# One load order on one queue, a warm-up in pieces, a new step list, and the own logits' copy on VectorE

### What is the reference?

```python
x = x + xattn0(_layernorm(x), ctx)   # 8 heads of 64, windowed softmax, Wq Wk Wv Wo bo
x = x + ffn0(_layernorm(x))          # 8 groups of tokens, each with its own W1 b1 W2 b2, linear
x = x + xattn1(_layernorm(x), ctx)   # 16 heads of 16, sigmoid scores, Wq Wk Wv Wo
x = x + ffn1(_layernorm(x))          # soft mixture of 8 experts x 128 slots:
    logits   = einsum('bsd,etd->bset', rms_norm(x), rms_norm(slots))
    dispatch = softmax(logits, axis=1)              # over the 1024 tokens
    h        = gelu(einsum('bsd,bset->betd', rms_norm(x), dispatch) @ w1)
    combine  = softmax(logits over the 1024 slots)
    out      = combine @ (h @ w2)
```

### What was edited?

1. The loads of `wk0s`, `wv0s`, `wo0s` and `bo_s` move from ScalarE's queue to SyncE's, into the one list. The order there was b2, x.0, pack, w.0.0, q0, w.0.1, x.1, w.1.0, x.3, w.0.2, x.2, w.1.3, w.0.3, slot, kv1, ... and is now pack, k0, v0, w.0.0, q0, x.0, w.0.1, o0, bo, x.1, x.2, w.0.2, b2, w.0.3, w.1.1, kv1, w.1.0, slot, x.3, ...
2. The warm-up is six pieces of four matmuls in place of one of twelve. TensorE's order was warm, keys, fuse.0.0, values, xT.A.0, heads_k, fuse.0.1, heads_v, scores.0, and is now warm.0 to warm.4, keys, values, fuse.0.0, warm.5, heads_k, fuse.0.1, xT.A.0, heads_v, scores.0.
3. The rest of the list is new too: for TensorE steps move by a few places up to its end (for example combine.0 goes from behind own_sumT to behind expert.2.0).
4. The copy of the own tokens' logits out of PSUM (`own_l`, 128x256, once for each of 8 tiles) moves from ScalarE, between the exponential and its scaling, to VectorE, behind the reciprocal.

```diff
-WARM_UP = 12
+WARM_UP = 4
...
-keys_out stats.A.0 warm keys rstd.A.0 aggr.A.0 normed.A.0 xT_out.A.0 fuse.0.0 rstd.A.1 stats.A.1 values_out ld_b2 aggr.A.1
...
+bias keys_out ld_pack warm.0 warm.1 warm.2 warm.3 warm.4 keys stats.A.0 aggr.A.0 rstd.A.0 values_out rstd.A.1 ld_k0 values
+fuse.0.0 normed.A.0 heads_k_out warm.5 xT_out.A.0 stats.A.1 aggr.A.1 heads_k heads_v_lo heads_v_out fuse.0.1 xT.A.0 heads_v
...
+            def load_k0():
+                sp.dma_start(wk0s[:, :], wk0).then_inc(in_k0, 16)
+
+            def load_v0():
+                sp.dma_start(wv0s[:, :], wv0).then_inc(in_v0, 16)
+
+            def load_o0():
+                sp.dma_start(wo0s[:, :], wo0).then_inc(in_o0, 16)
+
+            def load_bo():
+                sp.dma_start(bo_s[:, :], bo.to_broadcast([P, D])).then_inc(in_bo, 16)
+
...
             a_ = nc.scalar
-            for dst, src, there in ((wk0s, wk0, in_k0), (wv0s, wv0, in_v0), (wo0s, wo0, in_o0)):
-                act.dma_start(dst[:, :], src).then_inc(there, 16)
-            act.dma_start(bo_s[:, :], bo.to_broadcast([P, D])).then_inc(in_bo, 16)
...
                               accum_out=sc["zcol"][:, m:m + 1]).then_inc(l_exp, 1)
-                copy(own_l[:, m * GT:(m + 1) * GT], pair(("L", m))[:, 0:GT], l_own)
                 act.wait_ge(l_rec, m + 1)
...
             def bias():
+                dve.wait_ge(in_pack, 16)
                 dve.wait_ge(consts, 5)
...
                 v_.reciprocal(sc["rcol"][:, m:m + 1], sc["zcol"][:, m:m + 1]).then_inc(l_rec, 1)
+                v_.tensor_copy(own_l[:, m * GT:(m + 1) * GT], pair(("L", m))[:, 0:GT]).then_inc(l_own, 1)
...
-            def warm():
-
-                pe_.wait_ge(consts, 1)
+            def warm(turn):
+
+                if turn == 0:
+                    pe_.wait_ge(consts, 1)
                 for _ in range(WARM_UP):
                     mm(bank[7][:, 0:P], ones[:, :], ones[:, :], start=True, stop=True, skip_group_check=True)
```

More of the change, by code:

```diff
@@ L50 @@
 ORDER = """
-keys_out stats.A.0 warm keys rstd.A.0 aggr.A.0 normed.A.0 xT_out.A.0 fuse.0.0 rstd.A.1 stats.A.1 values_out ld_b2 aggr.A.1
-rstd.A.2 heads_k_out normed.A.1 stats.A.2 heads_v_out scores_max.0 values aggr.A.2 xT.A.0 heads_v_lo heads_k scores_out.0
-ld_x.0 fuse.0.1 heads_v scores.0 bias rstd.A.3 xT_out.A.1 ld_pack stats.A.3 softmax.0 xT.A.1 fuse.0.2 ld_w.0.0 xT.Z.0
-softmax_sum.0 ld_q0 xT_out.Z.0 scores.1 softmax_rec.0 squares.0 ld_w.0.1 fuse.0.3 probsT.0 normed.A.2 softmax_out.0 l1_keys
@@ L55 @@
[L55 to L82, removed]
@@ L83 @@
-ld_w.2.3 expert.3.2 expert.3.3 finish ld_w.2.0 combine.2 combine.3 ld_w.3.1
+bias keys_out ld_pack warm.0 warm.1 warm.2 warm.3 warm.4 keys stats.A.0 aggr.A.0 rstd.A.0 values_out rstd.A.1 ld_k0 values
+fuse.0.0 normed.A.0 heads_k_out warm.5 xT_out.A.0 stats.A.1 aggr.A.1 heads_k heads_v_lo heads_v_out fuse.0.1 xT.A.0 heads_v
+rstd.A.2 scores_max.0 ld_v0 normed.A.1 stats.A.2 scores.0 fuse.0.2 xT.A.1 scores_out.0 xT.Z.0 fuse.0.3 scores.1 probsT.0
+xT.A.2 rstd.A.3 aggr.A.2 xT_out.A.1 softmax_sum.0 softmax_rec.0 softmax.0 softmax_out.0 normed.A.2 csplit.0 scores_max.1
@@ new lines @@
+rstd.B.0 l1_keys scores_out.1 xT_out.Z.0 fuse.1.0 xT_out.A.2 probsT_out.0 attend.0 scores.2 l1_keys_out l1_values fuse.1.1
+softmax_sum.1 softmax.1 stats.A.3 aggr.A.3 ld_w.0.0 probsT.1 se_scale squares.0 fuse.1.2 ld_q0 squares.1 ld_x.0 attend_out.0
+attend.1 softmax_rec.1 xT.A.3 softmax_out.1 scores_max.2 stats.B.0 xT.Z.1 rstd.B.1 aggr.B.0 ld_w.0.1 probsT_out.1 ld_o0
+normed.A.3 normed.B.0 ld_bo l1_values_out xT.B.0 xT_out.A.3 scores_out.2 xT_out.Z.1 fuse.1.3 xT_out.B.0 ffn.0 softmax.2
+softmax_sum.2 attend_out.1 csplit.1 se.0 probsT.2 scores.3 fuse.2.0 attend.2 rstd.C.0 softmax_rec.2 softmax_out.2 wqo_lo
@@ new lines @@
+stats.B.1 se_out.0 fuse.2.1 ffn_out.0 se.1 scores_max.3 probsT_out.2 aggr.B.1 scores_out.3 xT.B.1 stats.C.0 softmax_sum.3
+aggr.C.0 fuse.2.2 normed.B.1 ffn.1 attend_out.2 wqo softmax.3 softmax_rec.3 ld_x.1 fuse.2.3 xT.C.0 xT_out.B.1 probsT.3 xT.Z.2
+ld_x.2 normed.C.0 se_out.1 rstd.B.2 ffn_out.1 stats.B.2 softmax_out.3 se.2 stats.C.1 fuse.3.0 aggr.B.2 aggr.C.1 attend.3
+csplit.2 probsT_out.3 normed.B.2 query.0 xT_out.C.0 xT.B.2 xT.C.1 fuse.3.1 se.3 xT_out.Z.2 ffn.2 sig.0.0 query.1 xT.Z.3
+sig.0.1 se_out.2 fuse.3.2 normed.C.1 xT_out.B.2 fuse.3.3 attend_out.3 val.0.0 query_out.0 se_out.3 rstd.C.1 xT_out.C.1
@@ new lines @@
+val.0.1 sig.1.0 xT.C.2 ffn_out.2 stats.B.3 sig_out.0.0 xT.B.3 stats.C.2 aggr.B.3 sig_out.0.1 xT_out.Z.3 sig_out.0.2 proj.0
+aggr.C.2 normed.C.2 rstd.C.2 normed.B.3 query.2 query_out.1 sig.1.1 sig_out.0.3 ffn.3 val_out.0.1 xT_out.C.2 ld_w.0.2
+sig_out.1.0 proj_out.0 val.1.0 val.1.1 xT_out.B.3 csplit.3 sig_out.1.1 sig.2.0 stats.D.0 query_out.2 sig_out.1.2 ld_b2 proj.1
+aggr.D.0 ffn_out.3 xT.C.3 stats.C.3 aggr.C.3 rstd.B.3 rstd.D.0 sig_out.1.3 val_out.1.1 sig_out.2.0 normed.C.3 rstd.C.3 xT.D.0
+sig.2.1 normed.D.0 proj_out.1 query.3 sig_out.2.1 rstd.D.1 val.2.0 xT_out.C.3 sig_out.2.2 sig_out.2.3 stats.D.1 val.2.1
@@ new lines @@
+ld_w.0.3 normed_out.D.0 aggr.D.1 sig.3.0 proj.2 query_out.3 val_out.2.1 normed.D.1 xT_out.D.0 proj_out.2 stats.D.2 ld_w.1.1
+sig.3.1 sig_out.3.0 xT.D.1 ld_kv1 sig_out.3.1 rstd.D.2 sig_out.3.2 sig_out.3.3 aggr.D.2 normed_out.D.1 val.3.0 val.3.1
+ld_w.1.0 L_part.0.0 val_out.3.1 xT_out.D.1 normed_out.D.2 normed.D.2 proj_out.3 stats.D.3 proj.3 aggr.D.3 L_part.1.0 rstd.D.3
+xT_out.D.2 ld_slot ld_x.3 normed.D.3 xT.D.2 xT_out.D.3 ld_w.1.2 w2.0 normed_out.D.3 L_part.0.1 L_out.0 L_out.1 L_part.2.0
+xT.D.3 L_part.1.1 ld_w.3.1 L_part.0.2 L_out.2 L_part.0.3 T_out.0 T_out.1 L_part.1.2 L_part.2.1 L_out.3 L_out.4 L_part.2.2
@@ new lines @@
+L_out.5 ld_w.1.3 T_out.2 L_part.1.3 L_part.2.3 T.0 L.3 T.1 T_out.3 L.4 L.5 L_out.6 w1.0 T.2 S.0 T_out.4 w2.1 T.3 L.6 ld_w.2.0
+T_out.5 T.4 T.5 w2.2 S_out.0 S.1 L.7 T.6 w1.1 S.2 w1.2 w1.3 hidden.0.0 ld_w.2.3 S_out.1 L_out.7 w2.3 hidden.0.1
+hidden_out.0.0 hidden_out.0.1 ld_qo T.7 hidden.0.2 S_out.2 T_out.6 own_sum hidden_out.0.2 hidden_out.0.3 hidden.0.3
+hidden.1.0 hidden.1.1 expert.0.0 own_top hidden_out.1.0 expert.0.1 hidden_out.1.1 expert.0.2 hidden.1.2 expert.0.3 ld_w.2.1
+hidden_out.1.2 expert_out.0.3 own_topT hidden.1.3 hidden.2.0 spread own_topT_out expert.1.0 T_out.7 hidden_out.1.3
@@ new lines @@
+hidden_out.2.0 expert.1.1 ld_w.3.0 expert.1.2 expert.1.3 hidden.2.1 spread_out.0 spread_out.1 ld_w.2.2 S.3 hidden_out.2.1
+own_split.0 S_out.3 ld_w.3.2 hidden.2.2 hidden_out.2.2 hidden.2.3 hidden.3.0 ld_w.3.3 expert_out.1.3 own_split.1 expert.2.0
+hidden_out.2.3 combine.0 expert.2.1 expert.2.2 expert.2.3 own_sumT hidden.3.1 own_sumT_out expert_out.2.3 hidden.3.2
+expert.3.0 hidden_out.3.0 expert.3.1 hidden.3.3 hidden_out.3.1 expert.3.2 combine.1 hidden_out.3.2 hidden_out.3.3
+expert_out.3.3 expert.3.3 combine.2 finish combine.3
@@ L345, in load_slot @@
                 sp.dma_start(slot_s[:, :], slot).then_inc(in_slot, 16)
-            steps = {"ld_pack": load_pack, "ld_q0": load_q0, "ld_x": load_x, "ld_w": load_w, "ld_b2": load_b2, "ld_kv1": load_kv1, "ld_qo": load_qo, "ld_slot": load_slot}
+            steps = {"ld_pack": load_pack, "ld_k0": load_k0, "ld_v0": load_v0, "ld_o0": load_o0, "ld_bo": load_bo, "ld_q0": load_q0, "ld_x": load_x, "ld_w": load_w, "ld_b2": load_b2, "ld_kv1": load_kv1, "ld_qo": load_qo, "ld_slot": load_slot}
             for name, *which in STEPS:
```

### What did one profiled run look like?

How to read it: one execution, slowest core, us unless ns; L and a number is a source line. 1 busy time by engine, 2 the same in 40 slices (tenths; PEclk the granted TensorE clock), 3 DMA queues, 4 the chain that set the end, 5 groups by cost and what they waited for, 6 DMA issues and landing times.

```text
span 228.2 us, 4062 instructions; the slowest of 8 cores (224.5 to 228.2 us)
## 1 busy us (share of the span) xinstructions
PE 211.6 (93%) x1640; PEld 191.7 (84%) x1640; DVE 126.5 (55%) x270; ACT 99.1 (43%) x173; POOL 42.7 (19%) x55
## 2 busy tenths in 40 slices
PE   8049999999999999989979999999999999999994
PEld 8048878889987797977678969999999999999994
DVE  0030586957787534778563455438774794471502
ACT  2000334533454333446526779977464175343200
POOL 4010132392430003033530020122000007100000
PEclk9755999999999999999997999999999999999999
DMA  6999933998000000050040000000000000000001
GB/s 193 201 274 331 336 134 111 256 306 342 5 0 0 3 0 4 0 187 0 0 169 17 0 0 3 0 0 4 0 0 3 0 3 0 0 4 0 3 0 46
DMA packets 4772, 16.74 MB, mean 73 GB/s; under 512 B 529, under 2 KB 913, under 8 KB 4370
## 3 DMA queue, kind: packets, MB, share of 16 engines
q1 hardware_dynamic: 4178, 14.79, 20.4%
q10 hardware_dynamic: 576, 1.70, 2.8%
HBM read 16.23 MB, written 0.26 MB: 72 GB/s over the span
## 4 chain that ended last, share of the span: by engine, by line
PE 83%; DMA 5%; DVE 5%; ACT 3%; issue 1%; POOL 1%; SPq 0%; DVEq 0%; POOLq 0%
PE psum L285 18%; PE psum L287 17%; PE psum L286 17%; PE psum L995 13%; DMA pack<-in_packed 5%; PE psum L858 3%; PE psum L884 3%; PE psum L1042 2%; PE psum L1108 2%; PE psum L872 2%; PE psum L1058 1%; ACT ef L530 1%; DVE o_lo L594 1%; PE psum L911 1%; PE psum L953 1%
## 5 line engine op out<-in xcount | busy, mean ns | idle before, releaser
L995 PE MATMUL psum<-w12r 128*128 128x256 f32 x128 | 32.3, 399 | 0.0
L995 PEld LDWEIGHTS psum<-w12r 128*128 128x128 f32 x128 | 24.3, 199 | 3.5 <-issue 0.4
L560 ACT ACTIVATE hf<-psum 128x512 f32<-128x512 f32 x16 | 9.5, 596 | 23.4 <-PE psum L287 20.3
L285 PE MATMUL psum<-w_lo,h_hi 128*128 128x256 f32 x64 | 18.4, 287 | 0.0
L604 DVE BATCH_NORM_STATS2 small<-xs 128x6 f32<-128x256 f32 x32 | 11.9, 415 | 11.6 <-DMA xs<-in_x 11.3
L285 PE MATMUL psum<-e_lo,xn_hi 128*128 128x256 f32 x64 | 18.3, 287 | 0.0
L285 PE MATMUL psum<-slT_lo,w_hi 128*128 128x256 f32 x64 | 18.2, 284 | 0.0
L287 PE MATMUL psum<-slT_hi,w_hi 128*128 128x256 f32 x64 | 18.1, 283 | 0.0
L286 PE MATMUL psum<-e_hi,xn_lo 128*128 128x256 f32 x64 | 18.1, 283 | 0.0
L286 PE MATMUL psum<-slT_hi,w_lo 128*128 128x256 f32 x64 | 18.1, 283 | 0.0
L287 PE MATMUL psum<-w_hi,h_hi 128*128 128x256 f32 x64 | 18.1, 283 | 0.0
(11 more groups left out here) (202 smaller groups left out, 599.1 us busy)
## 6 DMA issues: line engine op xcount, KB each, us to landing
w12r<-in_fw SPq DMA_DIRECT2D x16, 512.0 KB, 13.9
w_f<-in_w SPq DMA_DIRECT2D x2, 1024.0 KB, 5.7
xs<-in_x SPq DMA_DIRECT2D x4, 256.0 KB, 13.7
slot_s<-in_slot SPq DMA_DIRECT2D x1, 1024.0 KB, 18.5
wk0s<-in_wk ACTq DMA_DIRECT2D x1, 512.0 KB, 3.4
wv0s<-in_wv ACTq DMA_DIRECT2D x1, 512.0 KB, 5.7
wo0s<-in_wo ACTq DMA_DIRECT2D x1, 512.0 KB, 8.0
wq0s<-in_wq0T SPq DMA_DIRECT2D x1, 512.0 KB, 12.9
```

Of the source, the lines that this page charges most:

```text
L285: nc.tensor.matmul(outp, lhs[0], rhs[1], start=start, stop=False, skip_group_check=True)
L560: a_.activation(hf[j % 2][:, :], bank[4 + j % 2], ACT.Gelu).then_inc(g_act, 1)
L995: last = mm(bank[5][:, m * D:(m + 1) * D], w12r[g % WBUFS][:, w1c + m * P:w1c + (m + 1) * P], w12r[g % WBUFS][:, w2c:w2c + D], start=c == ...
```

### How fast was the old version?

| quantity | value |
|---|---|
| time, median of 3 runs | 230.4 us (228.86 to 231.8) |
| time of the profiled execution | 230.08 us |
| its span, slowest core (core 2) | 228.2 us |
| spans of the 8 cores | 224.5 to 228.2 us |
| mean granted TensorE clock of the cores | 0.961 (core 2) to 0.977 (core 1) |
| TensorE busy | 211.6 us (93%) |
| VectorE busy | 126.5 us (55%) |
| ScalarE busy | 99.1 us (43%) |
| GpSimd busy | 42.7 us (19%) |
| bytes loaded and stored by DMA | 16.74 MB |
| sizes of the first loads | pack 354 KB, wk0s, wv0s, wq0s, wo0s and one part of w12r 512 KB each, xs 256 KB a group |

### Faster or slower?

Faster: a run takes 3.2% less time than it did.

The changed kernel takes 222.89 us (median of 4 runs, 222.12 to 224.12) beside 230.42 us before: ratio 0.968, 95% interval 0.9604 to 0.9756, so 7.5 us or 3.2% faster. The spans of its eight cores are 216.9 to 221.1 us, where they were 224.5 to 228.2 us.

A forecast was written before the change was run, and what follows sets the result against it. The prediction took TensorE, busy for 93% of the span, as the bound. Hole (8.74 us) and half clock (3.4 us) less warm-up (5.05 us) left 7.1 us, plus half a microsecond for rest and copy: 222.8 us, range 219 to 227.

The forecast's parts named there:

- the gain lies in TensorE's first microseconds: TensorE at the start: 8.74 us of hole and 3.4 us of half clock go, 5.05 us of warm-up come, leaving 7.1 us.
- what ends the hole: TensorE behind the warm-up: 8.74 us of idleness end with the packed input, which would land near 5 us after the change.
- the reordered rest and the copy: Later steps and the own logits' copy, off ScalarE's chain into the slot stage: together half a microsecond gained.
- every following load lands 1.5 us or more ahead of its turn: Loads behind the packed input and keys' weights: at 203 GB/s each lands 1.5 us or more before TensorE needs it.
- The hole and the clock: TensorE behind the warm-up: 8.74 us of hole go, and 1.6 + 1.8 = 3.4 us of half clock at keys and first weight product.
- The landing of the keys' weights: Head of the one queue: packed input and keys' weights, 866 KB at 203 GB/s, land near 5 us.
- The price of the warm-up: TensorE at the start: 40 warm-up records in place of 24 run to about 9.4 us; 24 more records cost 5.05 us.
- its 0.28 us off ScalarE's chain into the slot stage: Own logits' copy: its 0.28 us leaves ScalarE's chain, VectorE frees PSUM a little later; with the reordered rest, half a microsecond gained.
- The sum: Whole kernel: 8.74 us of hole and 3.4 us of half clock less 5.05 us of warm-up leaves 7.1 us, plus half a microsecond.

### Why the time was predicted, and which step was wrong

The kernel became 7.5 us faster (230.42 to 222.89 us), and 222.8 us was forecast. The main cause is that the in-order engines now take their first steps in the order in which the loads land, together with a load order that puts first what TensorE needs first. TensorE's hole of 8.74 us behind the warm-up is gone, and so is the half clock behind it. The new load order alone took 230.17 us, and the new step list with the old loads 232.21 us: neither brings anything without the other.

- **That the gain lies in TensorE's first microseconds was right in the main.** TensorE's idle time on the slowest core went from 16.6 to 10.2 us. A kernel with the new loads, the longer warm-up, the new list for the start only and two later steps moved took 224.66 us, which is 5.6 of the 7.5 us.
- **The step that failed is what ends the hole.** The prediction had TensorE's hole end with the packed input (`pack`), so that early loads and a longer warm-up would close it, and gave the reordered rest and the copy half a microsecond. With just the new load order the kernel took 230.17 us and with the longer warm-up too 231.06 us: TensorE waits for the keys' input `hcT`, which VectorE makes, and VectorE stood at the statistics of `xs` until 14.26 us, though `pack` had landed at 3.9 us. The page before pointed at the packed input because there it landed at 14.4 us, after `xs` at 11.3 us: the later of two gates hid the other. The description of the change has both: the first group's statistics (`stats.A.0`) left their place ahead of `keys`, and the load of their `xs` went from second to sixth.
- **There were more such gates.** With the new loads, the longer warm-up and `hcT` moved ahead of the statistics the kernel took 229.48 us, as TensorE then stood 2.18 us at the transposes of `x`, which the old list puts ahead of work that needs no `x`. With the new list up to the first group's scores in place of that it took 229.32 us, though its keys started at 7.74 us: from 31 us on TensorE waited up to 5.1 us for a softmax behind the fourth group's statistics (VectorE, 7.7 us at a load) and the slots' squares (ScalarE, 5.0 us at a load). With those two steps moved it took 224.66 us. So most of what the start had gained was lost at the next late loads.
- **The claim that every following load lands 1.5 us or more ahead of its turn missed for the third weight product.** Up to and with its weights 4,834 KB are queued, which at the prediction's 203 GB/s land at 24 to 25 us (an estimate), and its turn came at 23.0 us. On the slowest core they landed at 24.0 us; TensorE idled 0.99 us and the product took 3.40 us in place of 1.73 us (both in the chain that ended last). Core 2, on which TensorE had no wait there, had a span of 216.9 us, where the slowest had 221.1 us.
- **The hole and the clock were sized rightly.** The keys take 1.90 us (3.68 before) and the first weight product 1.95 us (3.73 before, in the same view). The landing of the keys' weights was estimated near 5 us and came 2 us later, at 1.17 + 5.9 = 7.1 us, still inside the warm-up, which ended at 8.3 us.
- **The price of the warm-up was too high.** 24 more records were put at 5.05 us. They cost 2.25 us at the head (7.30 less 5.05 us) and 1.05 us later, 3.3 us. Even this is not recoverable: with half the warm-up the kernel took 223.66 us, as TensorE waits 1.1 to 2.4 us for the keys' weights and then runs at half speed.
- **The copy did not leave the chain.** The prediction took its 0.28 us off ScalarE's chain into the slot stage and counted it, with the rest, as a gain. It moved into VectorE's chain of maximum and reciprocal, at 0.32 us: the stage's eight exponentials span 36.8 us on every core, and 36.2 us with the copy put back on ScalarE. That is 0.6 us lost, which the time does not resolve (223.31 us with it put back).
- **Why the total came out.** The sum had 8.74 + 3.4 + 0.5 - 5.05 = 7.6 us. The overpriced warm-up (by 1.75 us) and the forgotten wait and half clock at the third weight product (0.99 + 1.67 = 2.66 us) lie on opposite sides, and the step moves that were priced at next to nothing were the condition for the first two terms. That the forecast hit to 0.1 us is luck: the change held the moves that its reasoning left out, and its errors cancel.

### What carries over to other kernels?

Before you price an earlier load, walk through the step order of each engine between that load and the consumer: a step ahead of it that waits for another, later load holds it just as well, and the profile names only the gate that opened last. Loads and step lists of in-order engines have to be moved together, and the gain has to be followed past the start, since a step left ahead of a late load gives it back. Where the first real work must wait for a load, dummy matmuls up to that moment cost nothing measurable here (222.89 us with 24, 223.66 us with 12), and the work behind them ran at full speed. Before you move a step off an engine's chain, look whether it lands in the chain of the engine that it moves to.

### What did the runs show of the hardware?

The warm-up records were slower in the first microseconds, though the profile has the granted clock at 1.00 throughout. In the kernel after, TensorE did 6 to 7 of them a microsecond until 6 us and 11 between 7 and 8 us. Forty took 7.30 us there, and 6.10 us, 6.74 us and 7.24 us in three of the other kernels with the same loads. All warm-up records of the kernel after (ns min/median/max, first and last start):

```profile
L904 PE MATMUL psum<-ones x48: 272/386/581, 1.0 to 14.2; 128*128 128x128 f32 x48
```

No run here isolates this factor of about two. But a granted clock of 1.00 does not rule out half speed. On core 0 of the kernel with half the warm-up the keys took as long as the half-clock keys of before (3.68 us), in a stretch that the same trace has at 1.00 (timeline and window of core 0):

```profile
7.45 3.65 PE L895 MATMUL psum<-hcT,wk0s 128*128 128x64 f32 x16 [1.83 <-DMA wk0s<-in_wk]
```

```profile
5.00:10.00 5.00, 3.17 (x15) 2.90 (x15) 0.00 (x0) 0.00 (x0) 0.00 (x0) 1.00 1.00 268
```

So the durations have to be read beside the clock. The second finding is that like holes cost clock on one core and not on another: on the slowest core of the kernel after, waits of 0.82 us (until 21.45 us) and 0.99 us (until 24.00 us) were followed by a clock of 0.50 from 24 to 26 us and a weight product of 3.40 us; on core 0 of that kernel one wait of 1.48 us at the same place left the clock at 1.00 and the product at 1.99 us.
